# Mixture-of-experts rows: slot tables from one-hot products, gathers and scatters by block

**Profiler page.** The page is one execution under the profiler, slowest core; times in us unless marked ns, Lnnn a source line. Parts: engine busy times, 40 slices in busy tenths (PEclk is TensorE's granted clock), DMA queues, the critical chain, the costliest instruction groups (busy, mean ns, idle before and its releaser), DMA issues.

```text
span 3547.2 us, 32199 instructions
## 1 busy us (share of the span) xinstructions
PE 2674.8 (75%) x12586; PEld 2253.6 (64%) x12586; DVE 983.2 (28%) x2301; ACT 437.0 (12%) x782; POOL 1497.8 (42%) x1040
## 2 busy tenths in 40 slices
PE   0288677766219999999992388835499989999698
PEld 0177655555218888888882377734388877777475
DVE  0577654422200000000112000034411214544334
ACT  0011111111000000000000133211101111122122
POOL 2276687777777777777777411160000000000000
PEclk9986577677659999999995699966799999999799
DMA  9765444222236666666665588830054423333000
GB/s 397 259 203 155 120 90 108 1 1 1 30 43 148 149 151 147 151 150 146 140 141 126 194 296 282 287 92 10 11 152 132 138 86 103 104 102 91 27 15 22
DMA packets 244466, 443.40 MB, mean 125 GB/s; under 512 B 145218, under 2 KB 172064, under 8 KB 228312
## 3 DMA queue, kind: packets, MB, share of 16 engines
q1 hardware_dynamic: 104728, 377.77, 33.4%
q0 software_dynamic: 139616, 63.91, 13.8%
HBM read 380.71 MB, written 109.14 MB: 138 GB/s over the span
## 4 chain that ended last, share of the span: by engine, by line
POOL 37%; PE 28%; issue 11%; DMA 10%; DVE 9%; SPq 3%; ACT 1%; POOLq 0%; DVEq 0%; ACTq 0%
POOL weight_cells L355 18%; POOL count_cells L355 17%; PE PS L740 10%; PE PS L613 4%; DMA count_cells<-cnt,addr 3%; DMA hid<-slot_rows 3%; PE PS L786 3%; PE PS L601 3%; DMA weight_cells<-wts,addr 3%; PE PS L890 2%; PE PS L794 2%; POOL slot_rows L367 2%; SPq L250 1%; DVE stats_mix L916 1%; SPq L254 1%
## 5 line engine op out<-in xcount | busy, mean ns | idle before, releaser
L740 PE MATMUL PS<-big,hid 125*125 125x256 f32 (+1 forms) x6250 | 1365.5, 380 | 144.8 <-DMA hid<-weight_cells 138.6
L740 PEld LDWEIGHTS PS<-big,hid 125*125 125x125 f32 x6250 | 1171.8, 188 | 325.6 <-issue 144.0
L355 POOL DMA_INDIRECT weight_cells<-wts,addr x416 | 675.0, 1623 | 350.5 <-issue 146.7
L355 POOL DMA_INDIRECT count_cells<-cnt,addr x416 | 644.8, 1550 | 225.6 <-issue 142.8
L702 PE MATMUL PS<-hid,big 128*128 128x32 f32 x832 | 142.6, 343 | 186.3 <-DVE big L1079 181.2
L702 PEld LDWEIGHTS PS<-hid,big 128*128 128x128 f32 x832 | 143.3, 270 | 188.5 <-issue 182.3
L952 DVE TENSOR_TENSOR X<-X,big 125x1280 f32<-125x1280 f32 x20 | 29.9, 1493 | 649.7 <-ACT big L483 642.8
L376 POOL DMA_DIRECT2D slot_results<-hid x64 | 34.5, 540 | 292.8 <-DVE hid L1208 292.8
L786 PE MATMUL PS<-hid,big 128*128 128x128 f32 x1024 | 142.4, 298 | 2.0
L777 PE MATMUL PS<-ident,hid 128*128 128x128 f32 x128 | 27.0, 295 | 151.2 <-DMA hid<-slot_rows 151.2
L786 PEld LDWEIGHTS PS<-hid,big 128*128 128x128 f32 x1024 | 134.0, 211 | 9.7 <-issue 9.6
(11 more groups left out here) (228 smaller groups left out, 2751.6 us busy)
## 6 DMA issues: line engine op xcount, KB each, us to landing
hid<-weight_cells SPq DMA_DIRECT2D x150, 500.0 KB, 3.6
big<-in_L_experts SPq DMA_DIRECT2D x66, 1026.0 KB, 5.6
hid<-count_cells SPq DMA_DIRECT2D x100, 500.0 KB, 3.5
hid<-weight_cells SPq DMA_DIRECT2D x75, 562.5 KB, 3.8
weight_cells<-big POOLq DMA_DIRECT2D x25, 1562.5 KB, 53.5
count_cells<-zero_strip SPq DMA_DIRECT2D x25, 1562.5 KB
hid<-count_cells SPq DMA_DIRECT2D x50, 562.5 KB, 3.6
big<-keys SPq DMA_DIRECT2D x26, 1024.0 KB, 4.7
```

Source lines behind the costliest of these rows:

```text
L355: g.indirect_dma_start(to, bass.IndirectOffsetOnAxis(ap=addr[:, j:j + 1], axis=0), value[:, j:j + 1], None, compute_op=ALU.add).then_inc(S ...
L740: ins = T.matmul(bank(HB0 + q % HBN)[0:TP, 0:n], ring(k % RING, CHW)[0:TP, (d - lo) * TP:(d - lo + 1) * TP], HOP_IN[h][:, d, 0:n], start=( ...
```

**Old kernel.**

| | before |
|---|---|
| median of 3 runs | 3,538.57 us |
| profiled execution, its own time | 3,549.21 us |
| its span | 3,547.2 us |
| PE, weight load, DVE, ACT, POOL busy | 2,674.8, 2,253.6, 983.2, 437.0, 1,497.8 us |
| mean granted TensorE clock | 0.864 |

**Task.**

```python
gate_logits = x @ gate_w + gate_b
topk_vals, topk_idx = jax.lax.top_k(gate_logits, K)            # K = 2 of E = 16
topk_w = jax.nn.softmax(topk_vals, axis=-1)
h = jax.nn.relu(jnp.einsum('bsh,ehf->bsef', x, w1) + b1)       # 256 -> 512
expert_out = jnp.einsum('bsef,efh->bseh', h, w2) + b2          # 512 -> 256
sel = jnp.take_along_axis(expert_out, topk_idx[:, :, :, None], axis=2)
moe = jnp.sum(topk_w[..., None] * sel, axis=2)
y = x + moe                                                    # then a layer norm
```

**Modification.** The token rows are written to DRAM in order, five tiles at a time, while the third hop runs. DVE splits each pair's slot into a place (slot modulo 128) and a block, and builds two one-hot tables; one of them carries the number of the pair. PE multiplies them over the tokens into a 128 x 64 table that says which pair owns which slot, and DVE derives from it the token that each slot reads and the row to which its result goes. POOL then gathers each block's rows by that table and scatters its results to rows in order of the pairs (empty slots go to spare rows, and read token 0). SP loads weights and biases only. The combine reads the results with plain loads.

```diff
 # SP
+            def token_rows_out(i):
+                rows_of = Xd.rearrange("(t p) f -> p t f", p=TP)
+                sp.wait_ge(S("normed"), NB + i + 1)
+                for lo, hi in ((0, 112), (112, TP)):
+                    sp.dma_start(rows_of[lo:hi, i * BT:(i + 1) * BT, :], XN[lo:hi, i * BT:(i + 1) * BT, :]).then_inc(S("tokens_out"), 16)
...
+                    if h == 2 and m > BT and m % BT == 2:
+                        token_rows_out(m // BT - 1)
...
-            zero_rows = Xs.rearrange("(p k r) f -> p k (r f)", p=P, k=16)
-            sp.dma_start(zero_rows, Zd[:, 0:1024].unsqueeze(1).broadcast_to([P, 16, 1024])).then_inc(S("slots_clear"), 16)
-            after(sp, "slots_filled", 16 * 2 * NT)
+            token_rows_out(NB - 1)
+            sp.wait_ge(S("slot_tables"), 1)
             with sp.Fori(0, MB // BS) as i:
                 for s in range(BS):
                     after(sp, f"block_y{s}", i + 1)
                     b = i * BS + s
-                    sp.dma_start(xblk(s), Xs[bass.ds(b * P, P), :]).then_inc(S(f"block_in{s}"), 16)
...
+            for s in range(BS):
+                sp.wait_ge(S(f"block_stored{s}"), 16 * (MB // BS))
+            for i in range(NB):
+                for j in range(2):
+                    res = Yd[j * N:(j + 1) * N, :].rearrange("(t p) f -> p t f", p=TP)
+                    for lo, hi in ((0, 112), (112, TP)):
+                        sp.dma_start((H if j == 0 else ACC)[lo:hi, i * BT:(i + 1) * BT, 0:D],
+                                     res[lo:hi, i * BT:(i + 1) * BT, :]).then_inc(S(f"expert_rows{i}"), 16)
 # POOL
-            pool.wait_ge(S("slots_clear"), 16)
+            def gather_block(b):
+                if b >= BS:
+                    pool.wait_ge(S("slots_tr"), b - BS + 1)
+                g.indirect_dma_start(xblk(b % BS), None, Xd, bass.IndirectOffsetOnAxis(ap=token_of[:, b:b + 1], axis=0)).then_inc(S(f"block_in{b % BS}"), 16)
+
+            pool.wait_ge(S("tokens_out"), 16 * 2 * NB)
             pool.wait_ge(S("slot_tables"), 1)
-            for j in range(2):
-                for t in range(NT):
-                    g.indirect_dma_start(Xs, bass.IndirectOffsetOnAxis(ap=pos[:, j, t:t + 1], axis=0),
-                                         XN[:, t, :], None).then_inc(S("slots_filled"), 16)
-            for s in range(BS):
-                pool.dma_start(Ys[s * P:(s + 1) * P, :], yblk(s)).then_inc(S(f"block_stored{s}"), 16)
-            with pool.Fori(0, MB // BS) as i:
-                for s in range(BS):
-                    after(pool, f"block_y{s}", i + 2)
-                    pool.dma_start(Ys[bass.ds((i * BS + s) * P, P), :], yblk(s)).then_inc(S(f"block_stored{s}"), 16)
-            for s in range(BS):
-                pool.wait_ge(S(f"block_stored{s}"), 16 * (MB // BS + 1))
-            for t in range(NT):
-                for j in range(2):
-                    g.indirect_dma_start((H if j == 0 else ACC)[:, t, 0:D], None, Ys,
-                                         bass.IndirectOffsetOnAxis(ap=pos[:, j, t:t + 1], axis=0)).then_inc(S(f"expert_rows{t // BT}"), 16)
+            for b in range(BS):
+                gather_block(b)
+            for b in range(MB):
+                pool.wait_ge(S(f"block_y{b % BS}"), b // BS + 2)
+                g.indirect_dma_start(Yd, bass.IndirectOffsetOnAxis(ap=result_of[:, b:b + 1], axis=0), yblk(b % BS), None).then_inc(S(f"block_stored{b % BS}"), 16)
+                if b + BS < MB:
+                    gather_block(b + BS)
 # PE
+            for j in range(2):
+                pe.wait_ge(S("placed"), j + 1)
+                for t in range(NT):
+                    ins = T.matmul(bank(4)[:, 0:MB], at_place[j][:, t, :], at_block[j][:, t, :],
+                                   start=(j == 0 and t == 0), stop=(j == 1 and t == NT - 1))
+            ins.then_inc(S("slot_tokens"), 1)
 # DVE, in the loop over the two choices j, after pos
+                link(V.tensor_scalar(mx5_t(0).bitcast(I32), pos[:, j, :], 7, None, ALU.arith_shift_right))
+                link(V.tensor_copy(mx5_t(1), mx5_t(0).bitcast(I32)))
+                link(V.scalar_tensor_tensor(out=mx5_t(2), in0=mx5_t(1), scalar=-float(P), in1=rdeg[:, :], op0=ALU.mult, op1=ALU.add))
+                V.tensor_scalar(mx5_t(3), tok_id[:, :], float(j * N), None, ALU.add)
+                V.tensor_tensor(at_place[j], iota_j[0:TP, :].unsqueeze(1).broadcast_to([TP, NT, P]),
+                                mx5_t(2).unsqueeze(2).broadcast_to([TP, NT, P]), ALU.is_equal)
+                link(V.tensor_tensor(at_block[j], iota_j[0:TP, 0:MB].unsqueeze(1).broadcast_to([TP, NT, MB]),
+                                     mx5_t(1).unsqueeze(2).broadcast_to([TP, NT, MB]), ALU.is_equal))
+                V.tensor_tensor(at_block[j], at_block[j], mx5_t(3).unsqueeze(2).broadcast_to([TP, NT, MB]), ALU.mult).then_inc(S("placed"), 1)
+                dve.wait_ge(S("placed"), j + 1)
 # DVE, after block_e
+            dve.wait_ge(S("slot_tokens"), 1)
+            found, blank = (cs_all(k) for k in range(2))
+            link(V.tensor_copy(found, bank(4)[:, 0:MB]))
+            link(V.scalar_tensor_tensor(out=blank, in0=found, scalar=0.0, in1=no_token[:, :], op0=ALU.is_equal, op1=ALU.mult))
+            V.scalar_tensor_tensor(out=result_of[:, :], in0=found, scalar=-1.0, in1=blank, op0=ALU.add, op1=ALU.add)
+            link(V.tensor_scalar(found, found, -1.0, 0.0, ALU.add, ALU.max))
+            link(V.tensor_scalar(blank, found, float(N), -float(N), ALU.is_ge, ALU.mult))
+            link(V.tensor_tensor(token_of[:, :], found, blank, ALU.add))
             dve.sem_inc(S("slot_tables"), 1)
...
-                dve.wait_ge(S(f"expert_rows{i}"), 16 * 2 * BT)
+                dve.wait_ge(S(f"expert_rows{i}"), 16 * 4)
```

More of the change, by code:

```diff
@@ L155, in program @@
         block_e = sb("block_e", [P, MB], I32)
+        token_of = sb("token_of", [P, MB], I32)
+        result_of = sb("result_of", [P, MB], I32)
+        tok_id = sb("tok_id", [TP, NT])
+        no_token = sb("no_token", [P, MB])
         route = sb("route", [P, 12, 8])
@@ L180, in program @@
         cs = [scratch(400 * k, 1, 400, TP) for k in range(10)]
+        at_place = [big[0:TP, at_acc + j * NT * P:at_acc + (j + 1) * NT * P].rearrange("p (t q) -> p t q", t=NT) for j in range(2)]
+        at_block = [hid[0:TP, j * NT * MB:(j + 1) * NT * MB].rearrange("p (t b) -> p t b", t=NT) for j in range(2)]
         small = scratch(4096, 12, E0).rearrange("p (k e) -> p k e", k=12)
@@ L216, in program @@
         Kd = dram("keys", [NW, P, WC])
-        Xs = dram("slot_rows", [MB * P, D])
-        Ys = dram("slot_results", [MB * P, D])
+        Xd = dram("token_rows", [N, D])
+        Yd = dram("expert_results", [2 * N + MB * P, D])
         strip_of = {n: t[0:CELLS, :].rearrange("(m p x) o -> m p (x o)", m=NT, p=P) for n, t in (("w", Aw), ("c", Ac))}
@@ L232, in program @@
         FN = {"L0": 8, "L1": 2}
-        NCONST = 11
+        NCONST = 13
         HOP_IN = {0: H, 1: ACC, 2: H, 3: ACC, 4: H}
@@ L334, in _ @@
             g.iota(own_j[:, :], [[1, WC]], base=-int(BIG), channel_multiplier=0, allow_small_or_imprecise_dtypes=True).then_inc(S("constants"), 1)
-            pool.wait_ge(S("constants"), 7)
+            g.iota(tok_id[:, :], [[TP, NT]], base=1, channel_multiplier=1, allow_small_or_imprecise_dtypes=True).then_inc(S("constants"), 1)
+            g.iota(no_token[:, :], [[P, MB]], base=2 * N + 1, channel_multiplier=1, allow_small_or_imprecise_dtypes=True).then_inc(S("constants"), 1)
+            pool.wait_ge(S("constants"), 9)
             g.affine_select(out=ident[:, :], in_=ident[:, :], compare_op=ALU.not_equal, fill=1.0, base=0,
@@ L1181, in _ @@
             sm = lambda k: small[0:TP, k, :]
+            mx5_t = lambda k: scratch(4300 + k * NT, 1, NT, TP)
+            cs_all = lambda k: scratch(4400 + k * MB, 1, MB)
             smi = small.bitcast(I32)
@@ L1203, in _ @@
                 dve.sem_inc(S(f"block_y{s}"), 1)
-            with dve.Fori(0, MB // BS) as i:
+            for s in range(BS):
+                dve.wait_ge(S("slots_yp"), s + 1)
+                V.tensor_tensor(yblk(s), bank(2 * s)[:, 2 * P:4 * P], b2b[:, s, :], ALU.add).then_inc(S(f"block_y{s}"), 1)
+            with dve.Fori(1, MB // BS) as i:
                 for s in range(BS):
                     after(dve, "slots_yp", i * BS + (s + 1))
-                    after(dve, f"block_stored{s}", i * 16 + 16)
+                    after(dve, f"block_stored{s}", i * 16)
                     V.tensor_tensor(yblk(s), bank(2 * s)[:, 2 * P:4 * P], b2b[:, s, :], ALU.add).then_inc(S(f"block_y{s}"), 1)
```

**Effect.** New time over old: 1.0174, so slower.

The changed kernel takes 3,605.36 us (median of 4 runs, 3,593.4 to 3,607.03) against 3,538.74 us (4 runs, 3,529.68 to 3,548.34). The ratio is 1.0174, with a 95% interval of 1.0157 to 1.0192: slower by 1.7%, outside the forecast range. The profiled execution took 3,607.03 us, with a span of 3,605.3 us, 58.1 us more than before.

The account below looks back on a forecast made before the run. The prediction had the kernel wait first for POOL's 50 scatters, then for the chain of row loads in the block loop. Its terms, 64 - 24 + 10 = 50 us, gave 3,489 us, range 3,464 to 3,525 us.

Parts of the forecast that it names:

- the step behind it: Between block loop and TensorE's next-layer work, 39.82 us: ten gathers and their landing become four plain loads, 10 us saved.
- The start: Ahead of the first expert matmul: 50 indirect scatters go, tables ready at 1,934 us, matmul at about 1,941 us, 64 us earlier.
- DVE's one-hot tables: Before the block loop: DVE's added products for each choice take up to 9.4 us, 19 us for both.
- the 50 TensorE passes of the second choice: Before the block loop, on PE: 7.4 to 11 us, half hidden behind DVE's block chain.
- the sentence that takes 1.5 us more in each of 16 rounds of four blocks: Block loop: scatter, issue, gather and landing replace a 6.86 us load, 1 to 3.6 us more; 1.5 taken, 24 us lost.
- The strongest way to a slower kernel: Block loop: gathers queue behind weight loads, land in over 10 us, adding about 6 us a round, 96 us, ending at 3,561 us.

**Why the prediction was wrong.**

Said again in short: the expert products were to start 64 us earlier, the loop over the 64 blocks to lose 24 us, and the step behind it to gain 10 us, which made 3,489 us with a range of 3,464 to 3,525 us. The kernel took 3,605.36 us, against 3,538.74 us before.

**The main cause.** The block loop went from 315.7 us to 448.1 us, which is more than the whole loss, because the rows of each block arrive later after the result that frees their buffer, and too little of TensorE's work covers that time. TensorE transposes the rows of a block two blocks ahead of finishing a result, so that only one further block's work lies between a result and the need for the rows that it lets in. Before the change SP's plain load landed 4.0 us (median) after its issue. Now POOL first scatters the result (0.98 us), then has 0.31 us of issue, and then gathers (5.9 us at the median from the gather's start to its landing): 7.2 us, 3.2 us more. TensorE waits for rows about as often as before, 30 times in place of 31, but 4.7 us each in place of 1.4 us, and its clock falls in these longer waits. With the same gathers and scatters, but each gather issued ahead of the wait for the result (one block earlier in POOL's order), the loop took 296.1 us and the kernel 3,453.22 us, 2.5% faster than the kernel before the change.

This is the loop of all five kernels, where the clock and TensorE's busy time are those of the whole loop:

| kernel | loop, us | waits for rows, us | TensorE busy, us | granted clock |
|---|---|---|---|---|
| before the change | 315.7 | 44.4 (31 times) | 268.6 | 0.95 |
| changed | 448.1 | 139.9 (30) | 306.7 | 0.84 |
| changed, gather ahead of the scatter | 357.1 | 74.9 (41) | 279.9 | 0.93 |
| changed, plain loads of rows in order | 321.3 | 44.6 (30) | 273.2 | 0.93 |
| changed, gather one block earlier | 296.1 | 31.7 (32) | 259.6 | 0.99 |

**The start came as forecast, in part by luck.** The tables' last instruction stands at 1,928.3 us, where 1,934 us were forecast, and the first expert product came 65.8 us earlier (64 forecast). But all of this stage stood earlier in the profiled execution of the changed kernel. The same DVE instruction, just ahead of the new tables, started at 1,894.5 us in place of 1,900.9 us, and POOL's first addition to the counts, 850 us before it, had been 6.8 us earlier already; no run shows why. Counted from the DVE instruction the tables came after 33.8 us, with 33.1 us forecast, and the first expert product gained 59.4 us. The steps were sized well: DVE's one-hot tables took 14.2 us (up to 19 forecast), and the 50 TensorE passes of the second choice 10.8 us, half of the 21.6 us of all 100 (7.4 to 11 forecast); 6.8 us of them came after DVE had finished the block table, where half had been forecast to be hidden behind it.

**The step behind the loop was right.** 39.5 us became 28.2 us, a gain of 11.3 us (10 forecast).

**The loop failed, at the sentence that takes 1.5 us more in each of 16 rounds of four blocks.** It lost 132.4 us where 24 were forecast. Three things are wrong in it.

- *What the new path was compared with.* The forecast set scatter, issue, gather and landing, 7.7 to 10.5 us, against a load of 6.86 us, and so found 1 to 3.6 us more. The terms that it names add up to 6.7 to 9.5 us; nothing stands behind the other microsecond. The path itself was sized about right: it measured 7.2 us by its medians. But 6.86 us was the longest of the loads in the chain, and the median load took 4.0 us. The difference is 3.2 us, and each wait grew by that much, from 1.4 to 4.7 us.
- *How often it is paid.* The chain of waits before the change has one late load in four blocks, and the forecast charged the difference once in a round of four. But TensorE already waited for rows 31 times in the 64 blocks, about twice in a round; the second wait was short and off the chain. When every load takes 3.2 us longer, both waits grow, and the load stands in the chain after every two blocks: 32 turns of 14.0 us. In all the waits for rows grew by 95.5 us.
- *TensorE's own time.* It was taken as fixed. In the loop TensorE was busy for 38.1 us more for the same passes, because products that follow a long wait run at the lower clock.

```profile
2005.00:2320.00 315.00, 268.57 (x1661) 235.49 (x1660) 26.77 (x63) 97.29 (x319) 33.47 (x62) 0.95 0.83 286
```

```profile
1940.00:2387.00 447.00, 306.70 (x1657) 274.29 (x1656) 26.76 (x63) 96.94 (x318) 119.62 (x123) 0.84 0.58 200
```

These are the loops before and after in the table of stretches (us, busy us of PE, PEld, DVE, ACT, POOL, granted clock, DMA share, GB/s). 95.5 and 38.1 us are 133.6 us, against the measured 132.4 us.

Two runs part the loss in another way. With the gather issued ahead of the scatter, and nothing else changed, the loop took 357.1 us, 91.0 us less. With the gathers replaced by plain loads of rows in order, in a kernel that leaves the gather out and so works on other rows, it took 321.3 us, a further 35.8 us less. The two make 126.8 of the 132.4 us.

Two stretches of one turn in the changed kernel show what a wait costs beyond itself (columns as in the two lines above). Each holds the 16 passes of one block's first products; the first stretch begins behind a wait of 4.6 us.

```profile
2198.90:2202.20 3.30, 3.30 (x17) 3.30 (x16) 0.00 (x0) 0.39 (x1) 0.00 (x0) 0.50 0.65 262
2204.60:2206.30 1.70, 1.70 (x17) 1.70 (x16) 0.42 (x1) 0.39 (x1) 0.68 (x1) 1.00 0.00 0
```

The granted clock is 0.50 in the first and 1.00 in the second, its levels of 1.2 and 2.4 GHz, and the passes take twice as long in the first. The Trainium skill, page "TensorE: Matmul & The Clock Gate", section "What's actually happening", names these two states as cold and warm; the trace agrees, with 3.30 and 1.70 us for the same passes. So a wait in a loop of short bursts is paid for a second time. That the clock follows from the waits, and is not a cause of its own, is shown by the kernel with the gather one block earlier: its waits for rows lasted 1.9 us at most, and the granted clock of its loop was 0.99, against 0.84.

The strongest way to a slower kernel had been named in the right place, the gathers' latency in the loop, but with a condition that was not needed, landings of over 10 us, and at 3,561 us it too fell short of the 3,605.36 us. Landings of 5.9 us were enough, since nearly all of the added time was waited for, twice in each round of four blocks.

The loop of the kernel with the gather one block earlier, 296.1 us, still has scatter, gather and landing in its chain, while the DMA engines were busy for 90% of a stretch of 280 us. Which of the two holds it was not tried.

**What to carry to other kernels.**

Before one engine takes over a load in a loop, write down what the load will wait for in that engine's program order: work of the same engine in front of it is a part of its latency. Count the slack behind the result that frees the buffer: four buffers gave this loop the cover of one block's work, as TensorE takes in rows two blocks ahead of the result. Count it load by load, at the median and not at the one load that the chain of waits shows; the short waits off the chain are the next to stand in it. A gather whose buffer is free earlier than the result of the same slot can be issued then: moving these few lines was worth more (152 us, 3,605.36 to 3,453.22 us) than the whole change had promised.

**What the runs showed of the hardware.**

- An indirect DMA of 128 rows of 1 KB took POOL 0.97 us to issue, one of 125 rows 1.18 us (the scatters of the kernel before).
- A plain load of 128 rows by SP and an indirect gather of as many by POOL, both among the same weight loads of 1,026 KB a block, landed in 4.0 us (1.9 to 7.4) and 5.9 us (5.2 to 8.0) from the start of the instruction. The gather stood behind the block's weight load and the plain load ahead of it. With the gather ahead of it, too, it landed in 5.5 us (3.5 to 7.8). The Trainium skill, page "DMA: Bandwidth & Descriptors", section "Issuing engine by pattern", gives simple loads to Sync and indirect ones to GPSIMD, and calls DMAs issued by Sync generally faster than those of GPSIMD. The trace agrees: 1.5 to 1.9 us at the median, with the gather's 0.97 us on POOL in it.
- The changed kernel's gathers never landed in less than 5.2 us; issued ahead of the scatter and of the block's weight load they landed in as little as 3.5 us.
- The 16 passes of one block's first products took 1.70 us at the full clock and 3.30 us after a wait of 4.6 us. Behind waits of at most 1.9 us, in the kernel with the gather one block earlier, the granted clock of the loop stayed at 0.99.
